# A graph-attention layer over a streamed adjacency: three ring slots in place of four

## What was changed

The ring has three slots, so the load of slab m waits for the end of the second `Sign` on slab m - 3 in place of slab m - 4. Slots and semaphores are counted by `RA` everywhere.

```diff
     DC = 2
     DJ = NT // DC
     DS = CH // DC
-    RA = 4
+    RA = 3
     RM = 4
```

## What the kernel has to compute

```python
def layer(adj, h, W, a):
    Wh = h @ W
    Wh1 = Wh @ a[:OUT_F, :]
    Wh2 = Wh @ a[OUT_F:, :]
    e = jax.nn.leaky_relu(Wh1 + Wh2.T, ALPHA)
    attention = jnp.where(adj > 0, e, jnp.float32(NEG_FILL))
    attention = jax.nn.softmax(attention, axis=1)
    h_prime = attention @ Wh
    return jax.nn.elu(h_prime)
x = _layernorm(x + layer(adj, x, L0_gnn_W, L0_gnn_a), axis=-1)
```

## Where the time went without the edit

| what | value |
|---|---|
| time, median of 3 | 764.47 us |
| profiled execution: time, span | 763.93 us, 761.9 us |
| ACT busy | 593.9 us (78%) |
| DVE busy | 446.1 us (59%) |
| POOL busy | 415.8 us (55%) |
| PE busy | 353.2 us (46%) |
| q1 (slabs, x, out) | 276.97 MB, 88.7% of 16 engines |
| q0 (table, gathers) | 21.54 MB, 8.0% |
| chain that ended last: DMA adj_ring | 66% of the span |
| idle time of ACT's `Sign` (L442) for the adj_ring DMA | 137.5 us |
| issue to landing, 64 KB load of w_tr | 1.8 us (median) |
| x loaded at the start | 8 x 512 KB, ahead of the slabs |

### One profiled run, no edit

How to read it: one execution, slowest core, us unless ns; L and a number is a source line. 1 busy time by engine, 2 the same in 40 slices (tenths; PEclk the granted TensorE clock), 3 DMA queues, 4 the chain that set the end, 5 groups by cost and what they waited for, 6 DMA issues and landing times.

```text
span 761.9 us, 16438 instructions
## 1 busy us (share of the span) xinstructions
PE 353.2 (46%) x6364; PEld 306.4 (40%) x6364; DVE 446.1 (59%) x1784; ACT 593.9 (78%) x497; POOL 415.8 (55%) x403
## 2 busy tenths in 40 slices
PE   5931322636263353625346362633537264385354
PEld 4821212526152352615235261523427153375244
DVE  5594327374563837456383745637374584859896
ACT  2895667796978879696887969697786968779875
POOL 1010576637275573727557373756737377775753
PEclk9955555757557575755756575575756556577657
DMA  8999999999999999999999999999999999999951
GB/s 345 428 422 428 419 402 410 404 421 406 415 409 407 417 404 414 406 413 408 404 415 405 410 405 412 409 405 409 403 393 407 402 409 401 399 385 414 405 220 35
DMA packets 34286, 299.56 MB, mean 393 GB/s; under 512 B 9242, under 2 KB 11306, under 8 KB 17056
## 3 DMA queue, kind: packets, MB, share of 16 engines
q1 hardware_dynamic: 21312, 276.97, 88.7%
q0 software_dynamic: 12896, 21.54, 8.0%
HBM read 298.32 MB, written 8.45 MB: 403 GB/s over the span
## 4 chain that ended last, share of the span: by engine, by line
DMA 66%; ACT 20%; issue 8%; DVE 3%; PE 3%; ACTq 0%; DVEq 0%
DMA adj_ring<-adj_t 66%; ACT mask_ring L442 14%; ACT L451 2%; ACT agg L452 2%; ACT expd L451 1%; PE psum L1097 1%; ACT x_turn L486 1%; PE psum L1146 1%; PE psum L1084 1%; DVE pack_tmp L562 0%; DVE pack_sum L565 0%; ACT L459 0%; PE psum L1112 0%; ACT L486 0%; DVE spread L799 0%
## 5 line engine op out<-in xcount | busy, mean ns | idle before, releaser
L442 ACT ACTIVATE mask_ring<-adj_ring,half 128x2048 bf16<-128x2048 int32 x256 | 498.2, 1999 | 139.4 <-DMA adj_ring<-adj_t 137.5
L414 POOL DMA_INDIRECT vals<-table,nbr_i x320 | 346.0, 1081 | 262.5 <-DVE nbr_i L674 141.6
L1112 PE MATMUL psum<-pack,mask_ring 128*128 128x8 bf16 x4096 | 147.3, 168 | 371.4 <-ACT mask_ring L442 371.3
L1112 PEld LDWEIGHTS psum<-pack,mask_ring 128*128 128x128 bf16 x4096 | 129.0, 103 | 410.8 <-ACT mask_ring L442 404.7
L623 DVE MAX8 word<-psum 128x8 f32<-128x512 f32 x64 | 44.7, 698 | 123.4 <-PE psum L1112 114.2
L1146 PE MATMUL psum<-vals,ident 128*128 128x129 f32 x640 | 112.9, 337 | 3.3 <-DVE vals L786 3.1
L1146 PEld LDWEIGHTS psum<-vals,ident 128*128 128x128 f32 x640 | 101.3, 244 | 3.6 <-DVE vals L786 3.3
L420 POOL DMA_INDIRECT vals<-table,over_i x64 | 64.0, 1001 | 24.5 <-issue 19.8
L628 DVE MAX8 word<-left 128x8 f32<-128x512 f32 x64 | 44.5, 695 | 2.2
L786 DVE TENSOR_TENSOR vals<-vals,wgt 128x2580 f32<-128x2580 f32 (+2 forms) x19 | 44.8, 2359 | 0.7
L625 DVE MATCH_REPLACE8 left<-word,psum 128x512 f32<-128x512 f32 x64 | 43.6, 681 | 0.0
(11 more groups left out here) (133 smaller groups left out, 486.7 us busy)
## 6 DMA issues: line engine op xcount, KB each, us to landing
adj_ring<-adj_t SPq DMA_DIRECT2D x127, 2048.0 KB
vals<-table,nbr_i POOLq DMA_INDIRECT x320
table<-vals POOLq DMA_DIRECT2D x4, 1040.0 KB, 20.3
x_all<-x SPq DMA_DIRECT2D x8, 512.0 KB, 6.5
out<-x_all SPq DMA_DIRECT2D x1, 3328.0 KB
adj_ring<-adj_t SPq DMA_DIRECT2D x2, 1024.0 KB, 18.0
vals<-table,over_i POOLq DMA_INDIRECT x64, 6.8
out<-x_all SPq DMA_DIRECT2D x5, 128.0 KB
```

What stands on the lines that cost most here:

```text
L414: nc.gpsimd.indirect_dma_start(out=found[:, k, t, s, :], out_offset=None, in_=table, in_offset=bass.IndirectOffsetOnAxis(ap=nbr_i[:, k, t, ...
L442: nc.scalar.activation(mask_ring[:, n % RM].rearrange("p q i -> p (q i)"), adj_ring[:, m % RA, n % DS * CJ:(n % DS + 1) * CJ].rearrange("p ...
L1112: op = nc.tensor.matmul(psum[:, it % 4, at:at + WJ], mask_ring[:, n % RM, q, :], pack[:, :], start=False, stop=True, skip_group_check=True)
```

## On the chip

The kernel now needs 1.0% more time.

The changed kernel takes 772.64 us (median of 4 runs, 770.07 to 773.63) against 764.36 us: 8.3 us more, ratio 1.0103, 95% interval 1.0091 to 1.0115. Its profiled execution took 771.92 us with a span of 769.9 us.

What follows compares the result with a forecast made beforehand. The prediction took the stream of slabs, with full DMA engines, to bound the kernel. It added 3 us at the start and 4 us at the elu batches to 764.5 us, giving 771.5; it predicted 771 us, range 764.3 to 783.

Steps and rivals of the forecast that it cites:

- The engines are full, so a gap is not won back: Mid-stream: DMA engines are full (share 1.01, 408 GB/s), so nothing later can win back an idle engine; no separate size.
- The start: First slabs: slot 0 freed just in time, slots 1 and 2 late; two gaps of 1.5 us, 3 us together.
- The gap before slab 3: At the start: slot 0 freed at 27.4 us, just in time for transfers ending near 28.5, so no loss counted.
- x and three slabs at 363 GB/s: At the start: x and three slabs, 10.5 MB at 363 GB/s, were to end near 28.5 us.
- the 1.2 us from a slot's release to the first bytes: At the start: about 1.2 us from release to first bytes, opening a 1.5 us gap at each of two slots.
- The elu: Where elu sits between two Signs: 9.4 us against 10.3 to 11.0 queued; 0.3 us on some 14 batches, 4 us.
- the unevenness that the prediction named: At the elu batches: unevenness among the 16 DMA engines can eat the about 1 us left spare.
- The other side: Start and every elu: writes and gathers fill gaps, spare microsecond holds, time stays 764.5 us; chance within 0.3% 0.26.
- The first half: At the start: the table's writes and the gathers fill the gaps, so the stream loses nothing there.

## Afterwards

### Why the prediction was right, and where its terms were off

The prediction was 771 us (its terms add up to 771.5), a loss of 3 us at the start and 4 us where a batch's elu stands between the two `Sign` operations of a slab; the kernel took 772.64 us, 8.3 us more than before. The mechanism held and both sizes were near, but in part by luck: the start was sized without a cost that it has, and the reckoning at the elu was too long in one term.

The main cause is that with three slots the queue of slab loads runs dry, at two kinds of place, and that a stream which keeps the DMA engines full wins little of the time back. The runs separate the two. Three slots for the first nine slabs only, and four from then on, cost 4.4 us (769.27 against 764.9 us). Four slots for the first eight slabs and three afterwards cost 3.05 us (767.95 against 764.9 us; 1.6 to 3.9 us by the interval). With the four slots at the start, and elu moved behind a slab's second `Sign`, three slots cost nothing that the runs can tell (765.01 against 764.51 us, ratio 1.0005, 0.9996 to 1.0015). With four slots throughout, the move of elu is worth nothing (764.71 against 764.51 us).

Point by point:

- *The engines are full, so a gap is not won back.* Shown in the main: with the short ring at the start alone, slab 6 was 5.9 us late and slabs 7 to 9 up to 7.6, the last slabs 4.9 us, and the time was 4.4 us longer. Some of the delay goes again, most of it stays.
- *The start: slab 3 just in time, gaps of 1.5 us before slabs 4 and 5, 3 us together.* Mis-sized: 4.4 us (4.2 us by the bytes that the changed kernel misses from 25 to 50 us). By their missing bytes the two gaps came to 1.5 us (34 to 37 us) and 1.2 us (41 to 44 us), but not as idle time, which is what the prediction counted. From 34 to 37 us the DMA share fell only from 1.01 to 0.82, some 0.5 us of idle time, while the rate fell from 429 to 210 GB/s: the transfers were also slow to start again. The gap before slab 3 that was put at zero is there too (333 in place of 421 GB/s from 28 to 31 us, 0.6 us), and so is a dip from 47 to 52 us (346 in place of 410 GB/s, 0.8 us). Two small slips cost little: x and three slabs at 363 GB/s make 28.9 us, not 28.5, and the 1.2 us from a slot's release to the first bytes, which no row gave, measured 1.0 us.
- *The elu: a turn of 9.4 us against 10.3 to 11.0 us queued, about 1 us spare that uneven engines can eat, 0.3 us lost on each of 14 batches.* The size was near: the term of 4 us came out as 3.05 us, and as 3.75 us by the other way of asking (moving elu alone took the changed kernel from 772.64 to 768.89 us). The turn was rather shorter. From a slab's last packet to its semaphore it is 0.45 us (730.58 to 731.04 us before, 739.26 to 739.70 us after the change), the `Sign` starts 0.02 us later (a load's end at 79.84, the `Sign` at 79.86 us), and from a slot's release to the load's first packet it is 1.0 us (34.1 to 35.1, 40.6 to 41.6 us, by the packets' records). With 7.3 us to the release that makes 8.8 us, so 1.5 to 2.2 us were spare for the engine that is last. The Trainium skill, "DMA: Bandwidth & Descriptors", section "Anatomy of one DMA — SWDGE (gpsimd) path", puts a transfer's fixed cost on the gpsimd path at about 2.0 us, mostly the completion after the last byte; the slabs go by SyncE's queue, and here the larger part, 1.0 of 1.45 us, stands ahead of the first packet. What the spare time met is the unevenness that the prediction named. A slab's sixteen completions are spread over 7.8 us with four slots, over 2.2 us with three and over 3.6 us with three and elu later (medians of slabs 40 to 120). That fits engines that are ahead, run no further than the ring lets them and then wait. Such a wait by itself need not cost time, since a slab is ready when its last engine is. The loss is not even: in the profiled execution one slab after the batch near 374 us lost 3.8 us, when one engine fell behind the other fifteen, and what other slabs lost (up to 1.8 us) was mostly gone a few slabs later. Why that engine fell behind just there stays open; that the loss hangs on the slot's release is shown by moving elu.
- *The other side: the table's writes fill the gaps at the start.* The first half could not be: the writes' first packets come near 48 us, after the gaps. Nor did the spare time hold at every elu, as the 3.75 us won by moving elu show.

What stays open: the two losses measured apart make 7.4 us, and the whole change 8.3 us (7.0 to 8.8 by its interval, so the two may agree). With three slots in a ring that keeps the room of four, as both of the kernels with a short ring for only part of the stream do, the loss was 10.4 us (775.26 against 764.9 us), so up to 3 us are not accounted for by the sum of the two. Moved addresses are not the cause of the loss, since it stays without them; whether they change its size was not settled.

### What to carry to other kernels

A ring's depth is set by its longest turn, not its mean one: from the last packet to the consumer's start, the consumer's work and whatever stands within it in program order, and from the release to the next first packet, against the transfer time still queued behind. Leave more than a bare margin: here a turn of 8.8 us against 10.3 to 11.0 us queued still lost some 3 us over the stream, and a turn of 5.4 us (elu moved, 3.9 us of hold, and the start mended) lost nothing that the runs can tell. Look for the few places where the consumer is held (a start, an epilogue between two halves of a buffer) before giving a slot away; moving a 3.3 us epilogue out from between two uses of a slot, and keeping the extra slot for the first eight slabs, made three slots as good as four here. And with a full DMA queue, most of a loss at the very start is in the final time.

### What the runs showed of the hardware

- A queue that ran dry restarts slowly, and the busy share hides it. Between 28 and 31 us the changed kernel has a share of 1.00 at 333 GB/s, the kernel before 0.99 at 421. The packets' records show why: a 16 KB packet of a slab takes 0.62 us (median, both kernels), but the first ones after the changed kernel's dry spells (near 28.6, 35.1 and 41.6 us) take 0.6 to 2.3 us, with medians of 1.2 to 1.5 us. The share counts a packet as busy for all of that time. After 80 us, packet time beyond 0.7 us sums to 155 us over the 16 engines in the changed kernel and 69 us in the one before. What makes them long was not tried.
- The engines are not even, and the ring sets how far they part. At the end of the kernel before, from 726 to 730 us, the last slab is down to three packets of 8 KB a us, at 0.31 us each: one engine, while the others have gone on to the output. It is some 6 us behind. In the changed kernel the same packets end by 739.3 us, and 13 of them still start from 738 us on: the engines stay closer together. So the lower rate in the middle of the changed kernel seems in part to be the faster engines held back to the last one, which by itself costs no time: the packets of the first 121 slabs are done 13.9 us later than before, but the `Sign` on slab 120 starts only 9.9 us later. The Trainium skill, "DMA: Bandwidth & Descriptors", section "Latency and other measured facts", says that two of the engines are usually slower in traces; the records here show one late engine but not which.
